# The tile step of a linear attention: value product, then routing six tiles back, with the ranks behind the heads

### What does this kernel compute?

```
x = x + xattn(layernorm(x), ctx)                  # x: 16 x 64 rows of 512
# linear attention, 16 heads of 32, per batch of 64 rows
h = layernorm(x)
q, k, v = elu(h @ Wq.T) + 1, elu(h @ Wk.T) + 1, h @ Wv.T
kv  = einsum('bnhd,bnhm->bhdm', k, v)
out = einsum('bnhd,bhdm->bnhm', q, kv) / (einsum('bnhd,bhd->bnh', q, k.sum(1)) + 1e-6)
x = x + out @ Wo.T
# experts
h = layernorm(x)
probs = softmax(h @ router_w.T)
topk_w, sel = top_k(probs, 2)                     # 2 of 8 experts for each row
x = x + sum over the 2 experts e of w_e * ((silu(h @ w1_gate.T) * (h @ w1_up.T)) @ w2.T)
```

### Which lines change?

TURN goes from 6 to 5 and ROUTE from 7 to 6, so that 14 steps are left. The norm is cut in two functions; its second half (reciprocal and scaling) comes first in VectorE's step. In the steps below TT the routing product of TensorE stands behind the value product instead of ahead of it. In the steps from TT on it stands behind the projection, with the ranks at the end of the step, and VectorE chooses and assigns at the end of its step.

```diff
-        KV, HEADS, ATT_T, PROJ, TURN, ROUTE = 1, 2, 3, 4, 6, 7
+        KV, HEADS, ATT_T, PROJ, TURN, ROUTE = 1, 2, 3, 4, 5, 6
         STEPS = TT + ROUTE
 ...
 # VectorE
             for t in range(STEPS):
-                if 0 <= t - ROUTE < TT:
+                if 0 <= t - TURN < TT:
+                    finish_rows(nc, dve, m, t - TURN, then, norm_sems)
+                if ROUTE <= t < TT:
                     choose(t - ROUTE)
 ...
-                if 0 <= t - ROUTE < TT:
+                if ROUTE <= t < TT:
                     assign(t - ROUTE)
                 r = t - PROJ
-                if 0 <= r <= TT:
-                    norm_rows(nc, dve, m, r, ready, then, norm_sems)
+                if 0 <= r < TT:
+                    start_rows(nc, dve, m, r, ready, then, norm_sems)
+                if t >= TT:
+                    choose(t - ROUTE)
+                    assign(t - ROUTE)
                 if t == TT + 1:
                     for u in range(AHEAD):
                         split_w1(0, u)
 ...
 # TensorE: route(t, sums) and rank(t) hold the matmuls and waits that stood in the loop
             for t in range(STEPS):
-                (routing product of tile t - ROUTE, for 0 <= t - ROUTE < TT)
                 if t < TT:
                     (value product of tile t)
+                if ROUTE <= t < TT:
+                    route(t, t - KV)
 ...
-                    if t >= ROUTE:
+                    if ROUTE <= t < TT:
                         pe.wait_ge(logits_read, t - ROUTE + 1)
+                    elif t >= TT:
+                        pe.wait_ge(ranks_read, t - ROUTE)
 ...
                     (heads of tile t - HEADS)
-                (ranks of tile t - ROUTE, for 0 <= t - ROUTE < TT)
+                if ROUTE <= t < TT:
+                    rank(t)
                 (attention turned, projection)
+                if t >= TT:
+                    route(t, TT)
                 (normed rows of tile t - TURN turned)
+                if t >= TT:
+                    rank(t)
```

More of the change, by code:

```diff
@@ L878, in norm_rows @@
 def norm_rows(nc, eng, m, t, source_ready, then, sems):
-    var_done, std_done, xn_done = sems
[L881 to L891, removed]
+    if t < TT:
+        start_rows(nc, eng, m, t, source_ready, then, sems)
+    if t >= 1:
+        finish_rows(nc, eng, m, t - 1, then, sems)
+def finish_rows(nc, eng, m, r, then, sems):
+    var_done, std_done, xn_done = sems
+    eng.wait_ge(std_done, r + 1)
+    then(nc.vector.reciprocal(m.rstd[:, r:r + 1], m.std[:, r:r + 1]))
+    nc.vector.tensor_scalar(m.xn[:, r, :], m.x2[:, r, :], m.mean_var[:, r, 0:1], m.rstd[:, r:r + 1],
+                            ALU.subtract, ALU.mult).then_inc(xn_done, 1)
+def start_rows(nc, eng, m, t, source_ready, then, sems):
+    var_done, std_done, xn_done = sems
+    source_ready(t)
+    then(nc.vector.bn_stats(m.stats[:, t, :], m.x2[:, t, :]))
+    then(nc.vector.bn_aggr(m.mean_var[:, t, :], m.stats[:, t, :]))
+    nc.vector.tensor_scalar(m.std[:, t:t + 1], m.mean_var[:, t, 1:2], LN_EPS, None, ALU.add).then_inc(var_done, 1)
 SPLIT = ("lwq", "lwk", "lwv")
@@ L1646, in down_part, with route, rank @@
                 last.then_inc(parts_done, 1)
+            def route(t, sums):
+                r = t - ROUTE
+                pe.wait_ge(xnt_done, r + 1)
+                pe.wait_ge(blocks_done, sums)
+                if r >= 1:
+                    pe.wait_ge(ranks_read, r)
+                for k in range(DT):
+                    last = nc.tensor.matmul(LOGITS, xn_t[:, k, r * P:(r + 1) * P], m.router_sb[:, k, :],
+                                            start=(k == 0), stop=(k == DT - 1))
+                last.then_inc(routed, 1)
+            def rank(t):
+                r = t - ROUTE
+                if r == 0:
+                    pe.wait_ge(rank_consts, 2)
+                pe.wait_ge(blocks_done, min(TT, t - KV + 1))
+                pe.wait_ge(logits_read, r + 1)
+                pe.wait_ge(chosen_done, r + 1)
+                nc.tensor.matmul(RANKS, before[:], chosen[:, r, :], start=True, stop=False)
+                pe.wait_ge(counted, r + 1)
+                nc.tensor.matmul(RANKS, ones[:], taken_before[:, r, :], start=False, stop=True).then_inc(ranked, 1)
             def slot(s, par, last):
@@ L1670, in _ @@
             for t in range(STEPS):
[L1671 to L1681, removed]
                 if t < TT:
```

### Where does the old version spend its time?

One profiled execution on the slowest core, in us unless ns is written; L12 is line 12 of the kernel. 1 busy time (PEld: TensorE's weight loads), 2 busy tenths in 40 slices (PEclk: granted clock), 3 DMA queues, 4 the chain that ended last, 5 costly groups with the idle time before them and its releaser, 6 DMA issues. The chain is left out here.

```text
span 2548.7 us, 41665 instructions
## 1 busy us (share of the span) xinstructions
PE 2398.7 (94%) x14609; PEld 2119.3 (83%) x14609; DVE 1293.1 (51%) x2151; ACT 1092.1 (43%) x1866; POOL 1075.7 (42%) x440
## 2 busy tenths in 40 slices
PE   8999999999999999999999999998479859999995
PEld 7798988899898898988989898897448648999994
DVE  3255555555555555555545545556474445555453
ACT  3354544444444454544544444454322114444341
POOL 2255555555555555555555555555320012111123
PEclk9999999999999999999999999999789969999998
DMA  4311121211112111121211112113131024443434
GB/s 151 104 40 47 45 59 41 70 46 40 52 40 73 42 54 46 45 60 41 69 47 40 50 41 74 44 51 108 44 113 50 17 91 137 149 148 136 160 136 132
DMA packets 150928, 186.95 MB, mean 73 GB/s; under 512 B 79552, under 2 KB 108992, under 8 KB 150720
## 3 DMA queue, kind: packets, MB, share of 16 engines
q1 hardware_dynamic: 144960, 169.55, 21.6%
q0 software_dynamic: 2560, 8.39, 1.0%
q10 hardware_dynamic: 3200, 6.29, 0.7%
HBM read 139.29 MB, written 44.89 MB: 72 GB/s over the span
## 5 line engine op out<-in xcount | busy, mean ns | idle before, releaser
L396 POOL TENSOR_TENSOR k_parts<-k_t,k_parts 64x1602 fp32r<-64x1602 f32 x128 | 426.4, 3331 | 450.2 <-DVE k_parts L461 450.1
L716 PE MATMUL ps_kv<-ctx_hi,wk_hi 128*128 128x256 f32 (+1 forms) x1536 | 463.8, 302 | 9.7 <-DVE ctx_lo L575 7.5
L716 PE MATMUL ps_kv<-ctx_lo,wk_hi 128*128 128x256 f32 (+1 forms) x1536 | 441.6, 288 | 0.0
L716 PE MATMUL ps_kv<-ctx_hi,wk_lo 128*128 128x256 f32 (+1 forms) x1536 | 441.5, 287 | 0.0
L507 DVE TENSOR_TENSOR probs_t<-ps_pt,probs_t 128x512 fp32r<-128x512 f32 x368 | 205.9, 559 | 445.4 <-ACT probs_t L626 443.1
L410 POOL TENSOR_TENSOR v_parts<-v,v_parts 128x832 fp32r<-128x832 f32 x128 | 283.3, 2213 | 336.5 <-ACT v_parts L644 334.9
L716 PE MATMUL ps_kv<-wv_hi,ctx_hi 128*128 128x512 f32 (+1 forms) x832 | 340.6, 409 | 0.0
L716 PE MATMUL ps_kv<-wv_hi,ctx_lo 128*128 128x512 f32 (+1 forms) x832 | 327.6, 394 | 0.0
L716 PE MATMUL ps_kv<-wv_lo,ctx_hi 128*128 128x512 f32 (+1 forms) x832 | 326.8, 393 | 0.0
L614 ACT ACTIVATE k_t<-ps_kv,bk_sb 128x256 f32<-128x256 f32 (+1 forms) x384 | 186.5, 486 | 312.2 <-PE ps_kv L716 307.6
L716 PEld LDWEIGHTS ps_kv<-ctx_hi,wk_hi 128*128 128x128 f32 x1536 | 292.3, 190 | 12.9 <-issue 11.2
(11 more groups left out here) (242 smaller groups left out, 4139.3 us busy)
## 6 DMA issues: line engine op xcount, KB each, us to landing
w_raw<-w_dram SPq DMA_DIRECT2D x96, 512.0 KB, 4.7
ctx_raw<-ctx_dram SPq DMA_DIRECT2D x81, 512.0 KB, 3.9
rows_in<-zeros SPq DMA_DIRECT2D x150, 128.0 KB, 3.5
ctx_raw<-ctx_dram SPq DMA_DIRECT2D x16, 644.0 KB, 5.0
q_blocks<-q_parts SPq DMA_DIRECT2D x256, 32.0 KB, 1.9
rows_out<-zeros SPq DMA_DIRECT2D x1, 6144.0 KB, 19.7
rows<-rows_in SPq DMA_DIRECT2D x8, 768.0 KB, 6.4
rows_out<-down ACTq DMA_DIRECT2D x8, 768.0 KB, 3.6
```

Source lines behind the costliest of these rows:

```text
L396: nc.gpsimd.tensor_tensor(k_parts[64 - 64 * s:128 - 64 * s, :], k_t[par][64 * s:64 * s + 64, g, :], k_parts[64 * s:64 * s + 64, :].bitcast ...
L716: last = nc.tensor.matmul(o, still, moving, start=(k == 0 and i == 0), stop=(k == DT - 1 and i == 2))
```

### How long did it take before?

| | |
|---|---|
| median of 3 runs | 2550.45 us (2549.43 to 2550.87) |
| the profiled execution: time / span of the trace | 2550.24 / 2548.7 us |
| TensorE (PE) busy | 2398.7 us, 94% of the span |
| VectorE (DVE), ScalarE (ACT), GpSimd (POOL) busy | 51%, 43%, 42% |
| granted TensorE clock over the span | 0.975 |
| step 0 begins, the last rank ends | 1946.55 us, 2082.5 us |

### What was expected?

It took TensorE's own chain to set the pace in the pipelined tile steps before the experts. Gains of 9 + 1 + 5 = 15 us, taken as 17, gave 2533.5 us, between 2526 and 2541.

### What happened to the run time?

Run time went down by 0.83%.

| | before | after |
|---|---|---|
| median of 4 runs each | 2549.94 us | 2529.23 us (2526.96 to 2531.41) |
| ratio | | 0.9917, 95% interval 0.9900 to 0.9934 |
| span of the profiled execution | 2548.7 us | 2525.4 us |
| step 1 begins / last rank ends | 1946.55 / 2082.51 us | 1948.33 / 2061.51 us |
| from the start of step 1 to the last rank | 135.96 us | 113.18 us |

The account below looks back on a forecast made before the run.

Parts of the forecast that it names:

- Steps 6 and 7: Tile steps 6 and 7: value product covers ScalarE's copy, about 12.7 us without a gap; step 8's projection 9 us ahead.
- The wait ahead of the ranks: From step 8 on, ranks wait for VectorE's addition, statistics and choice: a gap of 1.8 us behind each projection.
- Steps 9 to 11 gain only 1 us: Tile steps 9 to 11: the clock falls again behind the ranks' waits, so they gain only 1 us.
- The end: From the last projection (6.4 us) to the last rank: 12.6 us follow instead of 17.5, one step fewer; 5 us saved.
- All of it reaches the end: Row dispatch and first slot follow the last rank, so the whole gain, taken as 17 us, should reach the end.
- The sum of 15 us: Tile steps: 9 us by step 8, 1 us in steps 9 to 11, 5 us at the end.
- the 26 us given for a clock that never falls: Tile steps: the summed gain would be 26 us with the clock staying up.

### Why was the prediction right, and which terms it mis-sized?

**Main cause.** The new order inside the steps put matmuls where TensorE had waited for ScalarE's copy, so it stood still less and ran less at its lower clock. From the start of step 1 to the last rank the tile steps fell from 135.96 to 113.18 us: 11.75 us of it is idle time, and 11.0 us is the same 548 matmuls taking less time. With the new order but 15 steps instead of 14 they took 117.47 us, so in the traces the step saved accounts for 4.3 us and the order for 18.5 us (by the medians, 6 us and 15 us).

**Steps 6 and 7: right.** The prediction said that the value product of 2.75 us hides ScalarE's copy, that these steps then take 12.7 us without a gap, and that step 8's projection starts 9 us ahead. Step 6's projection to step 7's took 12.4 us at a granted clock of 1.00, and the lead was 9.4 us (71.7 against 81.0 us after the start of step 1). The step came out shorter by the routing product, priced at its 1.06 us from behind a wait; in a running stream it took 0.79 us. With the routing product put back ahead of the value product, the steps were 7.7 us longer and the kernel took 2534.76 us. Behind the first of its two waits of 2.2 us the value product took 4.25 us, and behind the second 2.87 us. The Trainium skill, "TensorE: Matmul & The Clock Gate", section "HAM oscillation — how this bites in real kernels", describes a kernel whose waits for data between groups of matmuls let the clock fall to half each time. The trace agrees at the first wait and not at the second.

**The wait ahead of the ranks: right.** From step 8 on the ranks of a tile stand behind the projection and wait for VectorE's choice. The prediction put that wait at 1.8 us behind each projection; it was 1.89 us behind all four.

**"Steps 9 to 11 gain only 1 us": too small.** This is the step that missed. The prediction let the clock fall again behind those waits from step 8 on, and so left steps 9 to 11 a gain of 1 us; the lead grew from 9.4 us at step 8's projection to 15.2 us at step 11's, 5.8 us. The heads behind the first wait still took 1.55 us and the projection of step 9 took 3.45 us, both at full clock; of the projections only those of steps 10 and 11 were slow, 4.4 and 5.2 us, and in the kernel before these took 4.7 and 6.4 us. With matmuls put into the waits, the way from step 8's projection to step 11's took 23.6 us instead of 25.1, so the lower clock cost 1.6 us there. Of the 5.8 us, 2.9 came in the step that leads to step 10's projection: the kernel before had VectorE's two weight splits (2.27 us) and the norm's second half (0.66 us) ahead of the choice. Another 2.5 us came in the next one, where the routing product and ScalarE's copy no longer stand between the statistics and the choice. With the old places in steps 8 to 13 put back, the splits were on the chain again, the heads of step 9 took 2.89 us, and the steps were 14.3 us longer.

**The end: a little too small.** From the start of the last projection to the last rank the prediction saved 5 us, as one step fewer is left, and 7.6 us were saved: the projection took 5.25 us where 6.4 were forecast, and what follows it 11.1 us where 12.6 were forecast. The step fewer is 4.2 us of it: with 15 steps in the new order this stretch took 20.6 us instead of 16.4.

**All of it reaches the end: right.** The steps were 22.8 us shorter and the kernel 21 us faster. The sum of 15 us was raised to 17 for the chance that the clock stays up; the 22.8 us lie between the sum and the 26 us given for a clock that never falls. The two sums put 11 us on the clock. That was too much: the steps came out 3.2 us short of the 26 us, and with the waits filled by matmuls the rank of step 11 ended 3.2 us earlier.

**The clock as a cause of its own.** Matmuls whose result nobody reads, put into the waits of the kernel before, left its waits in place and made it 6 us faster (2544.23 us): the value product of step 7 fell from 4.45 to 2.88 us. The same in the changed kernel brought the last two projections back to 3.45 and 3.55 us, but shortened the steps by 2.2 us only, and the medians (2526.55 against 2529.23 us) do not tell the two apart. So it is shown that the clock was part of the gain, and open whether what is left is worth anything.

**The norm's second half.** The prediction did not price it. Put back behind the first half, it made the turn of the normed rows wait 14.8 us in all, and the steps 16.3 us longer. What the three parts were worth when undone one at a time (7.7, 14.3 and 16.3 us) adds up to more than the gain, since each relies on the others.

### What carries over to other kernels?

Where a serial chain of small operations on other engines feeds TensorE, put a matmul group that needs nothing of it between the producer and its consumer, and move the part of VectorE's work that TensorE waits for to the front of its step; one pipeline step fewer brought a fifth of the gain here (4.3 of 22.8 us). Count a wait twice, as the wait itself and as the matmuls behind it at half clock, and give the second count a wide range: behind waits of 1.9 to 2.2 us it was anything from nothing to 3.2 us here. A trace shows in which stretch 2 us went, which medians of runs spread over 5 us cannot; but it is one execution.

### What did the runs show of the hardware that was not expected?

A wait of 1.89 us behind a projection did not always bring the clock down. In the changed kernel the heads behind the first such wait took 1.55 us, at a granted clock of 1.00 (2.4 GHz); with the same order in 15 steps, the heads behind the same wait took 2.88 us, at a granted 0.50 (1.2 GHz). What TensorE did just ahead was the same in both: a projection, the routing product of 8 columns, a turn, the wait. In steps 6 and 7 with the routing product ahead, the value product took 4.25 us behind the first wait of 2.2 us and 2.87 us behind the second. In the kernel before, behind one wait of 2.19 us KV, the key sums and the heads of step 8 took 7.4 us instead of the 4.2 of a full clock, and behind the next such wait the heads of step 9 took 1.55 us. So one such wait sometimes costs more than itself in clock, and sometimes nothing. The Trainium skill, "TensorE: Matmul & The Clock Gate", section "What's actually happening", has the clock at one of two levels by how busy the engine has been; that fits heads of 1.55 and 2.88 us, and no run here shows what decides between them.
